# Expert units laid across all experts of a head, and softmax divisions moved behind the weighted sums

## What was changed

1. A unit is now 64 experts x 2 hidden values of one head, so that all 16 units of a head take the same weight rows. The weights are turned once per half by fp32 matmuls with the identity, each head twice (rows 0 to 63 and 64 to 127), and copied to SBUF. `cut_weights`, `spread_weights`, the matrix `sel` and the bf16 parts are gone.
2. GELU takes a whole sextet and stays in PSUM (three pairs of banks in turn); VectorE multiplies PSUM by the turned weights into `hidden`. `HELD`, the number of units that `hidden` holds, goes from 96 to 48. The last steps of the second half's routing (`mark(1)`, `weigh(1)`) move into VectorE's loop.
3. Both softmaxes: exponentials are turned undivided. Row sums and reciprocals are taken while PE turns; the reciprocals are copied 16 (or 32) wide, turned by PE (`spread_shares`), copied by ScalarE and multiplied into the sums behind them. Both groups' scores share four banks.
4. The sink is a 37th key, put into the scores by a matmul of a row of ones. Matmuls on zeros are placed anew.

```diff
-HELD = 96
+HELD = 48
...
-W_CHUNKS, W_CHUNK, W_FROM, W_AT = 4, 512, 6, 10
+W_CHUNKS, W_CHUNK, W_FROM, W_AT, TURN_AT = 4, 512, 6, 18, 4
...
+    def spread_shares(self, pe, p, out):
+
+        pe.wait_ge(self.share_ready, p + 1)
+        queries = self.ident[:, :].rearrange("q (b x) -> q b x", x=QW)[:, :, 0:TOK]
+        for g in range(HG):
+            last = self.nc.tensor.matmul(images(out(g)), self.share[:, p, g, :, :].rearrange("q j d -> q (j d)"), queries,
+                                         start=True, stop=True)
+        last.then_inc(self.spread_done, 1)
...
-    def normalise(self, dve, p):
-        nc, den = self.nc, self.den[:, p, :]
+
+    def sum_up(self, dve, p):
         dve.wait_ge(self.exp_ready, p + 1)
-        nc.vector.reduce_sum(self.by_head(den), self.probs_of(p), AX.X).then_inc(self.steps, 1)
+        self.nc.vector.reduce_sum(self.by_head(self.den[:, p, :]), self.probs_of(p)[:, :, :, 0:self.keys], AX.X).then_inc(
+            self.steps, 1)
...
+        self.nc.vector.tensor_copy(self.share[:, p, :, :, 0:HD].rearrange("q g j d -> q (g j) d"),
+                                   spread(self.inverse[:, p, :], 2, HD)).then_inc(self.share_ready, 1)
...
-        nc.vector.tensor_tensor(self.probs_of(p), self.probs_of(p), spread(self.by_head(den), 3, TOK),
-                                ALU.mult).then_inc(self.probs_ready, 1)
...
-                for p in range(GROUPS):
-                    attn0.turn(pe, p)
-                    stay_warm(2, attn0.sums_bank(p))
-                    pe.wait_ge(v0_ready, 1)
+                attn0.turn(pe, 0)
+                attn0.turn(pe, 1)
+                pe.wait_ge(attn0.shifted, GROUPS)
+                stay_warm(2, 1)
+                for p in range(GROUPS):
                     attn0.weighted_sums(pe, p)
-                    stay_warm((4, 2)[p], (0, 5)[p])
+                    stay_warm(2, (4, 7)[p])
+                for p in range(GROUPS):
+                    attn0.spread_shares(pe, p, lambda g: ps[0:4 * HD, 4, g * NT + p * GT:g * NT + (p + 1) * GT])
...
-                def turn_weights(h):
-                    bank = pair_of_half(h)
+                def turn_weights(h, heads):
                     pe.wait_ge(weighed, h + 1)
-                    for q in range(HH // 2):
-                        to = turned_weights(bank + q)
-                        nc.tensor.transpose(to[:, 0:MAIN], ex[:, h, 2 * q:2 * q + 2, :].rearrange("t s m -> t (s m)"),
-                                            ident[:, :])
...
+                    for j in heads:
+                        for k in range(2):
+                            nc.tensor.matmul(turned_weights(h, j)[M_ * k:M_ * (k + 1), 0:MAIN], ex[:, h, j, :],
+                                             ident[:, :], start=True, stop=True)
...
-                    if t >= 3:
-                        pe.wait_ge(gelu_done, t - 2)
-                    for u in triple(t):
-                        half, j, c, _ = unit(u)
+                    if i >= 3:
+                        pe.wait_ge(mult_done, i - 2)
+                    to, _ = by_bank(i)
+                    for n, u in enumerate(sextet(i)):
+                        half, c, j = unit(u)
...
-                def spread_weights(i):
...
-                            last = nc.tensor.matmul(ps[:, pair_of_sextet(i) + b, at:at + len(run) * NT],
-                                                    held["sel"][:, row * 128:(row + 1) * 128],
-                                                    g_stack[:, n:n + len(run), :], start=True, stop=True)
-                    last.then_inc(w_done, 1)
...
                 for i in range(SEXTETS):
...
+                    if i + 3 < SEXTETS:
+                        first(i + 3)
+                    if i == TURN_AT:
+                        turn_weights(1, range(HH - 1))
...
+                    while quartets < UNITS // 4 and 4 * quartets + 3 <= sextet(i)[-1]:
+                        second(quartets)
+                        quartets += 1
...
-                for t in range(TRIPLES):
-                    act.wait_ge(h_done, t + 1)
...
+                for i in range(SEXTETS):
+                    act.wait_ge(h_done, i + 1)
+                    units, _ = by_bank(i)
+                    nc.scalar.activation(units, units, ACT.Gelu_apprx_tanh).then_inc(gelu_done, 1)
...
                 find_best(0)
                 centre_best(0)
-                mark(0)
                 shares(0)
                 find_best(1)
                 centre_best(1)
+                mark(0)
                 weigh(0)
-                cut_weights(dve, nc.vector, 0)
                 shares(1)
-                mark(1)
-                copy_weights(0)
-                weigh(1)
+                dve.wait_ge(wt_turned, 1)
+                for r in range(2):
+                    copy_weights(nc.vector.tensor_copy, 0, range(HH - 1), range(r, r + 1))
...
+                    if i == 1:
+                        mark(1)
+                    if i == 3:
+                        weigh(1)
...
-                    nc.vector.tensor_tensor(own, own, ps[:, pair_of_sextet(i):pair_of_sextet(i) + wide[0], 0:wide[1]],
+                    nc.vector.tensor_tensor(own.rearrange("p (b n) -> p b n", b=banks), units,
+                                            weights_of(i).rearrange("p (b u) t -> p b (u t)", b=banks),
                                             ALU.mult).then_inc(mult_done, 1)
...
+                def shared_out(p):
+                    dve.wait_ge(attn1.summed, p + 1)
+                    dve.wait_ge(share1_ready, p + 1)
+                    for half in range(2):
+                        rows = slice(64 * half, 64 * (half + 1))
+                        nc.vector.tensor_tensor(OT1[rows, :, group(p)], ps[rows, attn1.SUMS[p][half], 0:HG * GT].rearrange(
+                            "f (g q) -> f g q", g=HG), share1[rows, p, :].rearrange("f (g q) -> f g q", g=HG),
+                                                ALU.mult).then_inc(o1_ready, 1)
```

More of the change, by code:

```diff
@@ L209, in gpsimd, with start_scores @@
         for p in range(GROUPS):
-            self.nc.gpsimd.memset(self.probs[p][:, :].rearrange("q (h x) -> q h x", x=QW)[:, :, TOK:QW],
+            self.nc.gpsimd.memset(self.probs[p][:, :].rearrange("q (h x) -> q h x", x=QW)[:, :, self.keys:QW],
                                   0.0).then_inc(self.cleared, 1)
+        if self.sinks is not None:
+            self.nc.gpsimd.memset(self.share[:, :, :, :, HD:], 0.0).then_inc(self.cleared, 1)
+    def start_scores(self, pe):
+        ident, mask, ones = self.start
+        for j in range(4):
+            to = self.ps[:, j, 0:GROUPS * self.GROUP_COLS].rearrange("q (p x) -> q p x", p=GROUPS)
+            self.nc.tensor.matmul(to[:, :, 0:HG * self.keys], ident, spread(mask, 1, GROUPS), start=True, stop=False,
+                                  skip_group_check=True)
+            self.nc.tensor.matmul(to[:, :, TOK:HG * self.keys:self.keys], ones,
+                                  spread(self.sinks[0:1, j * HG:(j + 1) * HG], 1, GROUPS), start=False, stop=False,
+                                  skip_group_check=True)
     def scores(self, pe, p):
[L214 to L217, removed]
+        cols = p * self.GROUP_COLS
         for g in range(HG):
@@ L311, in copy_turned @@
         copy(self.pt[p][:, first:last, :].rearrange("k n q -> k (n q)"),
-             self.ps[:, self.BANK[p] + half, 0:(last - first) * 128]).then_inc(self.turned_copied, 1)
+             self.ps[:, self.TURNED[p][half], 0:(last - first) * 128]).then_inc(self.turned_copied[p], 1)
     def copy_sums(self, eng, copy, p, half):
@@ L316, in copy_sums @@
         rows = slice(64 * half, 64 * (half + 1))
[L317 to L347, removed]
+        copy(self.UT[rows, :, group(p)], self.ps[rows, self.SUMS[p][half], 0:HG * GT].rearrange(
+            "f (g q) -> f g q", g=HG)).then_inc(self.sums_copied[p], 1)
     def await_sums(self, eng, p):
-        eng.wait_ge(self.sums_copied, 2 * p + 2)
+        eng.wait_ge(self.sums_copied[p], 2)
 def free_size(shape):
@@ L460, in program @@
         share_steps, e_shared = sem("share_steps"), sem("expert_exp_shared")
[L461 to L465, removed]
+        wt_turned, w_totalled = sem("weights_turned"), sem("w_totalled")
+        wt_copied = [sem(f"weights_copied{h}") for h in range(HALVES)]
+        h_done, gelu_done, mult_done = sem("hidden_product"), sem("hidden_gelu"), sem("hidden_weighted")
         y_done = sem("second_product")
@@ L560, in unit @@
             half, rest = divmod(u, HU)
-            row, rest = divmod(rest, EBLK * HH)
-            blk, j = divmod(rest, HH)
-            return half, j, row + 8 * blk, row
-        def triple(t):
-            return range(3 * t, min(3 * t + 3, UNITS))
-        TRIPLES = -(-UNITS // 3)
+            c, j = divmod(rest, HH)
+            return half, c, j
         def sextet(i):
@@ L576, in at_unit, with by_bank, weights_of, turned_weights @@
             return u % HELD * NT
```

(111 more changed lines are left out.)

338 lines of the change are left out of this document (127 added, 211 removed).

## The computation

```python
# per image: 36 tokens of width 192 (patch embedding), 12 heads of 16
# 1. attention with relative positions
attn = softmax((q @ k + q . emb_k) * scale)
x = (attn @ v + attn . emb_v) @ w_proj + b_proj            # inside: LN before, residual around
# 2. product-key experts: S=8 heads, R=16, M=64 experts, H=32 hidden, K=4 chosen
z = einsum('nd,sdr->nsr', xf, P)
scores = einsum('nsr,smr->nsm', z, C)
topv, topi = top_k(scores, 4);  w = softmax(topv)
h = gelu(einsum('nsr,nskrh->nskh', z, W1[topi]) + b1[topi])
yl = einsum('nskh,nskhr->nskr', h, W2[topi]) + b2[topi]
comb = einsum('nskr,nsk->nsr', yl, w)
out = gelu(comb @ G1 + g1b) @ G2 + g2b
# 3. causal attention with rotary positions and a sink per head (one more key
#    with a score of its own and no value), output times rezero
# 4. SwiGLU layer with quantised activations and weights
```

## The kernel as it stood

| | us |
|---|---|
| median of 3 runs | 128.69 (127.39 to 129.42) |
| the profiled execution, time | 127.22 |
| the profiled execution, span of its slowest core | 125.3 |
| PE busy | 110.3 (88%) |
| DVE busy | 74.6 (60%) |
| ACT busy | 59.9 (48%) |
| POOL busy | 41.9 (33%) |
| first attention, scores to projection (about) | 22 to 39 |
| routing (choice of experts and their weights) | 44 to 53.5 |
| expert loop, with its last `second` | 53.5 to 84.7 |
| second attention, scores to projection | 96 to 108.7 |

### Its profile

One profiled execution on the slowest core, in us unless ns is written; L12 is line 12 of the kernel. 1 busy time (PEld: TensorE's weight loads), 2 busy tenths in 40 slices (PEclk: granted clock), 3 DMA queues, 4 the chain that ended last, 5 costly groups with the idle time before them and its releaser, 6 DMA issues.

```text
span 125.3 us, 3268 instructions; the slowest of 8 cores (124.1 to 125.3 us)
## 1 busy us (share of the span) xinstructions
PE 110.3 (88%) x1369; PEld 67.5 (54%) x1369; DVE 74.6 (60%) x198; ACT 59.9 (48%) x134; POOL 41.9 (33%) x50
## 2 busy tenths in 40 slices
PE   3979899956999999989999999996799988999961
PEld 1447379723675454656566666543396656545430
DVE  5000801696316489993697777883713776794991
ACT  3100130624234666999687666605406351767720
POOL 3000049999900024289000089993300000002100
PEclk9999999999999999999999999999999999999999
DMA  3999983986789999910000000000000000000001
GB/s 106 201 235 245 412 309 101 268 189 149 209 201 290 312 308 304 337 60 5 0 0 0 5 0 5 0 0 5 0 0 3 5 0 5 0 0 0 3 5 35
DMA packets 4007, 13.51 MB, mean 108 GB/s; under 512 B 1096, under 2 KB 1752, under 8 KB 3480
## 3 DMA queue, kind: packets, MB, share of 16 engines
q1 hardware_dynamic: 3592, 12.19, 33.7%
q10 hardware_dynamic: 400, 1.11, 3.4%
HBM read 9.94 MB, written 0.11 MB: 80 GB/s over the span
## 4 chain that ended last, share of the span: by engine, by line
PE 51%; DVE 20%; ACT 13%; DMA 9%; issue 3%; POOL 1%; SPq 1%; DVEq 0%; POOLq 0%
DMA pack_first_f<-in_pack_first_f_dram 9%; PE banks L900 8%; PE banks L882 7%; PE banks L596 5%; PE banks L856 5%; PE banks L778 3%; ACT hidden L1081 3%; PE banks L720 3%; DVE a_probs L305 3%; PE banks L955 3%; PE banks L233 2%; PE banks L738 2%; ACT L637 2%; DVE a_row_sum L293 2%; ACT a_probs L284 2%
## 5 line engine op out<-in xcount | busy, mean ns | idle before, releaser
L596 PE MATMUL banks<-zeros 128*128 128x512 bf16 x142 | 37.1, 393 | 2.6 <-DVE zeros L1153 2.1
L1281 DVE TENSOR_TENSOR hidden<-hidden,banks 128x864 f32<-128x864 f32 (+1 forms) x22 | 22.0, 1024 | 4.4 <-PE banks L882 4.2
L1081 ACT ACTIVATE hidden<-banks 128x432 f32<-128x432 f32 (+1 forms) x43 | 20.3, 518 | 6.7 <-PE banks L856 6.6
L596 PEld LDWEIGHTS banks<-zeros 128*128 128x128 bf16 x142 | 12.9, 100 | 17.0 <-issue 2.2
L637 ACT ACT_TABLE_LOAD x9 | 11.5, 1283 | 2.3 <-issue 2.2
L856 PE MATMUL banks<-z_parts_by_row,w_parts_by_row 99*128 99x144 bf16 x128 | 12.1, 226 | 0.4 <-ACT hidden L1081 0.3
L900 PE MATMUL banks<-hidden,pack_w_f 128*16 128x144 f32 x256 | 12.0, 290 | 0.0
L882 PE MATMUL banks<-weight_parts_by_row,pack_experts_b 96*128 96x432 bf16 (+2 forms) x53 | 11.5, 314 | 0.6 <-ACT weight_parts_by_row L632 0.3
L856 PEld LDWEIGHTS banks<-z_parts_by_row,w_parts_by_row 99*128 99x128 bf16 x128 | 9.2, 97 | 3.4 <-ACT hidden L1081 1.4
L1473 POOL TENSOR_TENSOR y_gained<-y,pack_ffn_f 72x512 f32<-72x512 f32 x1 | 1.3, 1267 | 26.1 <-DVE y L1368 26.1
L148 ACT ACTIVATE ln_rstd<-ln_mean_var,pack_first_f 72x1 f32<-72x1 f32 x6 | 1.8, 295 | 13.0 <-DVE ln_mean_var L114 13.0
(11 more groups left out here) (188 smaller groups left out, 187.3 us busy)
## 6 DMA issues: line engine op xcount, KB each, us to landing
w_parts_by_row<-w_part SPq DMA_DIRECT2D x6, 512.0 KB, 5.3
pack_ffn_f<-in_pack_ffn_f_dram SPq DMA_DIRECT2D x1, 1760.0 KB, 14.7
pack_attention_f<-in_pack_attention_f_dram SPq DMA_DIRECT2D x1, 1452.5 KB, 16.7
pack_w_f<-in_pack_w_f_dram SPq DMA_DIRECT2D x1, 1088.0 KB, 14.2
pack_w_f<-in_pack_w_f_dram SPq DMA_DIRECT2D x1, 1024.0 KB, 8.5
pack_sums_f<-in_pack_sums_f_dram SPq DMA_DIRECT2D x1, 800.0 KB, 14.1
pack_qkv_f<-in_pack_qkv_f_dram ACTq DMA_DIRECT2D x1, 576.0 KB, 11.3
pack_experts_f<-in_pack_experts_f_dram SPq DMA_DIRECT2D x1, 512.5 KB, 5.1
```

The costliest lines, as they stand in the source:

```text
L596: nc.tensor.matmul(ps[:, bank, :], zeros[:, 0:128], zeros[:, :], start=True, stop=True)
L1081: nc.scalar.activation(hidden[:, at:at + width], ps[:, t % 3, 0:width], ACT.Gelu_apprx_tanh).then_inc(gelu_done, 1)
L1281: nc.vector.tensor_tensor(own, own, ps[:, pair_of_sextet(i):pair_of_sextet(i) + wide[0], 0:wide[1]], ALU.mult).then_inc(mult_done, 1)
```

## Forecast, written ahead of the run

PE sets the expert loop's pace, DVE afterwards. Savings of 6.0 + 1.2 + 3.0 + 2.0 = 12.2 us, less 1 us for waits, take 128.7 to 117.5 us, range 114.5 to 121.

## On the chip

The kernel now needs 2.2% more time.

| | before | after |
|---|---|---|
| median, us | 128.36 (5 runs) | 130.79 (5 runs) |
| ratio to before | | 1.0215, 95% interval 1.0166 to 1.0264 |
| the profiled execution: time; span of its slowest core | 127.22; 125.3 | 132.66; 130.5 |
| PE, DVE, ACT, POOL busy, us | 110.3, 74.6, 59.9, 41.9 | 109.5, 74.2, 57.6, 38.9 |

The kernel became 2.1% slower; 117.5 us had been forecast.

What follows compares the result with a forecast made beforehand.

Steps and rivals of the forecast that it cites:

- its four savings: Expert loop 6.0, ahead of it 1.2, first attention 3.0 and second attention 2.0 us saved: 12.2 us in all.
- the strongest way to no gain: In the expert loop, a period of 1.5 us per sextet instead of 1.1 and a lower PE clock: about 129 us.
- a ring of three pairs of PSUM banks: In the expert loop, `first`, GELU and product run as one ring, banks held between products: loop 33 us.
- The expert loop, 6.0 us forecast as saved: Spreading matmuls (11.5 us of PE) go, DVE becomes the limit: loop of 31.2 us becomes 25.2.
- the 24.5 forecast: DVE's work in the expert loop: 22.0 us of products, about 2.5 for second-half marking, weighing and small quantisation steps.
- Ahead of the loop, 1.2 us forecast as saved: Before the expert loop, four bf16 cuts on DVE (0.33 to 0.49 us each) go; doubled turning and copies come.
- The first attention, 3.0 us forecast as saved: Of 15 us: sums, reciprocals and shares beside the turning, both groups overlapping, OT's product by groups: about 3.0 us saved.
- The second attention, 2.0 us forecast as saved: Of 12.7 us: sink steps and products leave the chain; spread, its copy and four products come: 2.0 us saved.
- The loads of the weights, forecast not to bind: The weights' loads should not bind, although their stage comes 3 us sooner.
- The 1 us given back for in-order waits: Taken off the 12.2 us sum of savings for waits of in-order engines against each other: 1 us.

## Afterwards

### Why the prediction was wrong

**The main cause.** The sum held only stages that the change made shorter, and not what its new order laid upon each other. Between the expert loop and the second attention the kernel lost 9.2 us on the core that was compared (core 3), for which the sum had nothing but 1 us; its four savings, 12.2 us in the forecast, came out at 6.2. 4.4 us are VectorE's normalisation waiting for GpSimd's rounding of the quantised weights, which the change had moved from beneath the loop to behind it (an operation of 4.52 us instead of 0.48). About 3.1 us are the half clock, nearly all of it in the QKV products (6.10 us for 24 matmuls instead of 3.18). About 1.7 us are the new way to the scores: at the full clock the stretch from the normalisation to the row maximum still took 8.5 us instead of 6.8. Of this some 1.2 us are the matmuls that put mask and sinks ahead of the scores (2.3 us instead of 1.05 from the last key matmul to the first score), and 0.4 is that the row maximum waits for the scores of both groups. With the rounding put back into the loop the kernel took 126.78 us, with PE kept busy around the loop 127.53, with both 123.87, against 130.79 for the change and about 128 for the kernel before. With nothing but the rounding put late in the old kernel, that one took 135.85 us. Those runs show the first two causes; the third is read from the traces, and no run takes it away.

**The clock, held as the strongest way to no gain.** The prediction named PE's longer gaps and a lower clock, but only as the case in which the time comes out at 129 us, and with a ring of three pairs of PSUM banks as its first cause, which would make the loop 33 us. The lower clock came; the long loop did not: it took 27.6 us, and 26.0 with PE kept busy and the same three pairs. The ring cost the clock in one place. Once the first three sextets fill the pairs, PE has nothing to multiply until the first product is done: it lay idle for 2.40 us (in the old kernel PE was busy 30.46 of the loop's 31.2 us), and on the eight cores the granted clock then stood at 0.50 for 3 to 7 us. In the thick of the loop, from 60 to 78 us, the clock was 1.00 on core 3, with PE busy 16.86 of 18.00 us. It fell at the edges: near the loop's start on every core, and then, by core, while the loop ran out, behind the late normalisation, or at both.

**The expert loop, 6.0 us forecast as saved.** The mechanism was right: PE had set the pace, VectorE does afterwards, and a product still takes 1.02 us. The size was not: first product to last fell from 30.7 to 27.6 us, by 3.1. 1.6 us of what was missing is the half clock (26.0 us with PE kept busy). 0.5 us is that the forecast started from the whole stretch of 31.2 us, where first product to last took 30.7. The last 0.8 us are waits: with the rounding early and PE kept busy, VectorE was busy 22.93 of the 26.0 us, less than the 24.5 forecast, but waited 3.0 us, 1.6 of them for GELU and the rest for PE, where the forecast left 0.7. PE's remaining work was put too small as well, at about 19 us: in that run it was busy 23.39 us, with the turning of the second half's weights and 1.8 us of matmuls on zeros in it.

**Ahead of the loop, 1.2 us forecast as saved.** 0.4 us (14.1 to 13.7). The cuts of 1.6 us went, but the doubled turning (1.09 and 0.85 us of PE) and the doubled copies (1.12 us of VectorE) came in their place: from the end of the weighing to the first product it is 3.9 us instead of 4.3.

**The first attention, 3.0 us forecast as saved.** 0.9 us. The overlap of the groups came, and with it a new wait: ScalarE now copies the values before its first exponential, and the load of the exponential's table stands behind that copy. The timeline of after, core 3:

```profile
24.54 0.48 ACT L959 COPY va<-banks 128x384 f32<-128x384 f32 x1 [3.06 <-PE banks L684]
...
25.04 1.28 ACT L300 ACT_TABLE_LOAD   x1
26.33 1.02 ACT L300 ACTIVATE a_probs<-a_probs 128x432 f32<-128x432 f32 x2
```

VectorE had the first group's scores shifted at 24.22 us, 2.1 us before the exponential starts. Before, the load ran from 22.30 us, while PE made the scores, and cost nothing. This is read from the traces; no run moves the copy back.

**The second attention, 2.0 us forecast as saved.** 1.8 us from row maximum to the last residual: right. But 1.7 us stand ahead of the row maximum in their place, in the mask and sink matmuls and in the wait for both groups' scores, which the sum did not hold.

**The loads of the weights, forecast not to bind.** Right: in the chain of after no transfer stands behind the first matmuls.

**The 1 us given back for in-order waits.** This was the place where 4.4 and 3.1 us should have stood. The diff showed both: `W_AT` from 10 to 18, with GpSimd's operations of 1.98, 1.89 and 5.37 us in the timeline behind it, and no `stay_warm` between the first turning of the weights and the first product. What the place of the rounding is worth, with what it does to the clock behind it, was measured: 4.0 us from the change as it stands, 3.7 us with PE kept busy.

### What to carry to other kernels

When a change makes a loop shorter or moves a side job in it, lay the side jobs' timelines over the stage behind the loop: an operation of 5.4 us that was free beneath products from PSUM cost 4.4 us beneath a normalisation, from one constant. When PE stops being the limit, its granted clock becomes part of the sum: look for the new idle stretches ahead of and behind the loop, and price the work in them at both levels. And put ScalarE's table load where it was hidden before changing the order of its instructions.

### What the runs showed of the hardware

- A VectorE normalisation (fp32 `tensor_scalar` of 72 x 192, SBUF to SBUF) that begins inside a GpSimd operation on SBUF ends 0.11 us after it: 88.55 and 88.44 us in the change, 91.87 and 91.76 in the old kernel with its rounding late, 87.34 and 87.23 with PE kept busy. With the early rounding, the one that began inside GpSimd's last operation ended 0.10 us after it (84.34 and 84.24). Row statistics, and products that read one operand from PSUM, kept their 0.36 and 1.05 us. "Who interferes with whom" of the Trainium skill's "SBUF — State Buffer" tells it as a lock and not as shared bandwidth; the four pairs of ends agree.
- GpSimd's last rounding step, with a bf16 result, took 5.37 us for 2048 columns; the step before it, of the same size with an fp32 result, 1.89.
- Once the clock had fallen, it stayed at the half through six more microseconds in which PE was busy 5.53 us (54 to 60 us, core 3, with the rounding cut to a few columns). So a short idle time costs more than itself: the 2.40 us around the first product were followed by 3 to 7 us at half speed. "TensorE: Matmul & The Clock Gate" of the Trainium skill, section "What's actually happening", puts the rate down to how busy the array has lately been; the traces agree in this: the fall followed those 2.40 us of idle time, and with PE kept busy there the clock stayed at 1.00.
